# Load order, the first chunk's loop order and the query splits of a cross-attention kernel

**Profile.** The page is one execution under the profiler, slowest core; times in us unless marked ns, Lnnn a source line. Parts: engine busy times, 40 slices in busy tenths (PEclk is TensorE's granted clock), DMA queues, the critical chain, the costliest instruction groups (busy, mean ns, idle before and its releaser), DMA issues.

```text
span 330.2 us, 6048 instructions; the slowest of 8 cores (326.6 to 330.2 us)
## 1 busy us (share of the span) xinstructions
PE 312.0 (94%) x2404; PEld 231.2 (70%) x2404; DVE 205.4 (62%) x273; ACT 190.7 (58%) x368; POOL 137.1 (42%) x106
## 2 busy tenths in 40 slices
PE   3689979999999999999999999999999999999995
PEld 3688969999998987655665665655655565676674
DVE  2349895405667998667766776777767665640053
ACT  4256583416731136677675876867856767965610
POOL 2000160110330113675576377466475746746600
PEclk9899999999999999999999999999999999999999
DMA  6996959999065000494791991982995806945733
GB/s 154 242 289 210 285 144 305 235 240 297 4 170 120 0 0 2 87 187 108 134 211 34 173 195 30 190 174 54 170 242 130 168 0 125 198 127 111 145 126 130
DMA packets 22635, 49.07 MB, mean 149 GB/s; under 512 B 2768, under 2 KB 12496, under 8 KB 22608
## 3 DMA queue, kind: packets, MB, share of 16 engines
q1 hardware_dynamic: 18000, 31.92, 35.8%
q0 software_dynamic: 4608, 16.78, 27.8%
HBM read 23.82 MB, written 3.15 MB: 82 GB/s over the span
## 4 chain that ended last, share of the span: by engine, by line
PE 78%; DMA 9%; ACT 4%; DVE 3%; POOL 2%; SPq 1%; issue 1%; ACTq 0%; POOLq 0%
PE first L938 17%; PE bank L951 15%; PE bank L965 15%; PE first L998 7%; DMA wq_raw<-in_wq 6%; PE bank L979 5%; PE bank L860 5%; PE bank L850 4%; PE first L860 3%; PE bank L862 2%; POOL chunk L426 2%; ACT probs L597 2%; PE first L850 2%; DMA ctx_raw<-in_ctxT 2%; DMA k_stack<-keys 2%; PE first L862 1%
## 5 line engine op out<-in xcount | busy, mean ns | idle before, releaser
L716 DVE TENSOR_REDUCE part_max<-first 128x1 f32<-128x804 f32 x128 | 122.1, 987 | 35.7 <-PE first L938 34.1
L597 ACT ACTIVATE probs<-bank 128x512 f32<-128x512 f32 (+1 forms) x208 | 110.2, 599 | 46.5 <-PE bank L951 38.3
L938 PE MATMUL first<-k_stack,q_stack 96*128 96x402 f32 x256 | 73.8, 370 | 1.1 <-DMA k_stack<-keys 0.8
L951 PE MATMUL bank<-q_stack,k_stack 128*128 128x512 f32 (+1 forms) x208 | 72.4, 412 | 2.3 <-ACT probs L597 2.3
L452 POOL TENSOR_TENSOR run_sum<-probs 128x1024 f32<-128x1024 f32 x24 | 59.6, 2484 | 32.6 <-ACT probs L597 32.5
L938 PEld LDWEIGHTS first<-k_stack,q_stack 96*128 96x128 f32 x256 | 42.2, 189 | 26.7 <-DVE part_max L716 14.0
L965 PE MATMUL bank<-probs,values 128*32 128x256 f32 (+1 forms) x832 | 53.2, 384 | 0.0
L951 PEld LDWEIGHTS bank<-q_stack,k_stack 128*128 128x128 f32 (+1 forms) x208 | 37.9, 185 | 15.7 <-ACT probs L597 11.3
L450 POOL DMA_DIRECT2D run_sum<-probs x32 | 27.7, 867 | 40.7 <-DMA run_sum<-probs 32.0
L965 PEld LDWEIGHTS bank<-probs,values 128*32 128x32 f32 (+1 forms) x832 | 23.0, 109 | 23.2 <-ACT probs L597 8.3
L820 PE MATMUL first<-x_parts,chunk 128*128 128x256 f32 x192 | 28.8, 313 | 9.6 <-ACT chunk L485 5.2
(11 more groups left out here) (85 smaller groups left out, 334.8 us busy)
## 6 DMA issues: line engine op xcount, KB each, us to landing
run_sum<-probs POOLq DMA_DIRECT2D x32, 512.0 KB, 5.6
k_stack<-keys SPq DMA_DIRECT2D x24, 201.0 KB, 4.4
wq_raw<-in_wq SPq DMA_DIRECT2D x7, 512.0 KB, 10.4
ctx_raw<-in_ctxT SPq DMA_DIRECT2D x16, 192.0 KB, 7.6
q_stack<-q_scr SPq DMA_DIRECT2D x24, 128.0 KB, 4.3
wo_raw<-in_wo SPq DMA_DIRECT2D x5, 512.0 KB, 5.2
wq_raw<-in_wkv SPq DMA_DIRECT2D x8, 256.0 KB, 4.2
ctx_raw<-in_ctxT SPq DMA_DIRECT2D x16, 128.0 KB, 4.3
```

Source lines behind the costliest of these rows:

```text
L597: nc.scalar.activation(probs[0:rows, t, h * BANK:(h + 1) * BANK], second[j % NSB][0:rows, :], ACT.Exp, scale=SCALE).then_inc(exp_done, 1)
L716: nc.vector.tensor_reduce(part_max[:, u, half:half + 1], first[:, 2 * half:2 * half + 2, 0:CH], AX.XY, ALU.max).then_inc(first_read, 1)
L938: last = nc.tensor.matmul(first[:, c, 0:CH], q_stack[n % NS][0:S3, u * P:(u + 1) * P], k_stack[n % NS][0:S3, c * CH:(c + 1) * CH], start=T ...
L951: nc.tensor.matmul(second[j % NSB][0:rows_of(kt), :], k_stack[n % NS][:, kt * P:kt * P + rows_of(kt)], q_stack[n % NS][:, h * BANK:(h + 1) ...
```

**Timings so far.**

| | before |
|---|---|
| time, median of 3 (us) | 332.36 (332.3 to 333.21) |
| profiled execution: time / span (us) | 332.36 / 330.2 |
| spans of the 8 cores (us) | 326.6 to 330.2 |
| TensorE busy (us, share) | 312.0, 94% |
| VectorE busy | 205.4, 62% |
| ScalarE busy | 190.7, 58% |
| GpSimd busy | 137.1, 42% |
| data moved in the second 8.3 us | 242 GB/s |

**Computes.**

```python
def _lora_linear(x, W, A, B):
    return x @ W + SCALING * (x @ A @ B)        # SCALING 2.0, rank 16
q = _lora_linear(hidden_states, Wq, Aq, Bq)     # (4, 512, 1024)
k = _lora_linear(traces, Wk, Ak, Bk)            # (4, 1601, 256)
v = _lora_linear(traces, Wv, Av, Bv)
k = jnp.repeat(k, 4, axis=1)
v = jnp.repeat(v, 4, axis=1)
scores = jnp.einsum('bhqd,bhtd->bhqt', q, k) / jnp.sqrt(HD)   # HD 32
attn = jax.nn.softmax(scores, axis=-1)
context = jnp.einsum('bhqt,bhtd->bhqd', attn, v)
return hidden_states + _lora_linear(context, Wo, Ao, Bo)
```

**Modification.** The low-rank inputs are loaded and split behind the seventh block of Wq, and the fold inputs behind the eighth. The fold products, of which seven stood between the query products, now stand there three times; the fourth follows the low-rank product of the queries and the others come one by one in the first chunk. The first chunk's context is loaded in turn with the key and value weights. The first chunk is computed with the contraction as the outer loop, its values five steps behind its keys. The query banks are copied and split one by one among the folds. GpSimd splits four of the first chunk's blocks instead of five. The loads of Wo, of the third chunk and of the fourth chunk change their places, the third Wo block is loaded behind the stacked keys, and the first scores begin eight steps, not four, into the late chunks.

```diff
--- before.py
+++ after.py
@@ -122,14 +122,17 @@
 FIRST_KEYS = K_UNIT[NC - 1, 0] + 1
 
 
-FOLDS_BEFORE = {(6, 0): (0, 1), (6, 4): (2,), (7, None): (3,), (7, 0): (4,), (7, 4): (5,), (KT, 0): (6,)}
-CTX_ON_POOL = 5
-CTX_BEHIND = {3: (0,), 4: (1,), 5: (2, 3), 6: (4, 5), 7: (6, 7)}
-XA_AFTER = 3
+LORA_AT, FOLD_AT = 6, KT - 1
+FOLDS_BEFORE = {(7, 2): (0,), (7, 6): (1,), (KT, 0): (2,)}
+FOLDS_AHEAD = 4
+CTX_ON_POOL = 4
+QUERIES_FROM = 2
+VALUES_BEHIND = 5
+WO_AMONG_VALUES = 2
 V_ORDER = [*range(NT - 2), NT - 1, NT - 2]
 V_FIRST = STARTS[LATE]
 LATE_STEPS = [(None, k) for k in range(KT)] + [(i, k) for i in range(V_FIRST, NT - 1) for k in range(KT)]
-NO_PAIRS = 4
+NO_PAIRS = KT
 V_STEPS = ((0, 1, 2), (3, 4, 5), (6, 7))
 assert KEY_ORDER[-1] == V_ORDER[-1]
 
@@ -334,34 +337,27 @@
                         sp.dma_start(wq_raw[:, 0, wq_piece(i)], wq[0:P, wq_piece(i)]).then_inc(wq_piece_loaded[i], 16)
                 else:
                     sp.dma_start(wq_raw[:, k % WQ_RAW, :], wq[k * P:(k + 1) * P, :]).then_inc(wq_loaded[k % WQ_RAW], 16)
-                if k == 2:
+                if k == LORA_AT:
                     load_lora(aq, bq)
-                if k == 3:
+                if k == FOLD_AT:
                     sp.dma_start(fold_a_raw[:, :], fold_a_in).then_inc(fold_loaded, 16)
                     sp.dma_start(fold_b_raw[:, :], fold_b_in).then_inc(fold_loaded, 16)
             for k in range(KT):
                 sp.wait_ge(wq_lo, wq_split(KT - WQ_RAW + k // 2))
                 sp.dma_start(wkv_raw[:, k, :], wkv_in[k * P:(k + 1) * P, :]).then_inc(wkv_loaded[k], 16)
-            for c in (0, 1):
+                load_ctx(0, k)
+            for c in (1, 2):
                 for k in range(KT):
                     load_ctx(c, k)
             for i in range(KT // 2):
                 sp.wait_ge(q_lo, i + 1)
                 sp.dma_start(q_scr[2 * i * P:2 * (i + 1) * P, :, :].rearrange("(m p) c q -> p m c q", p=P),
                              queries[:, 2 * i:2 * i + 2, :, :].bitcast(F32)).then_inc(q_stored, 16)
-            for k in range(KT):
-                load_ctx(2, k)
-            sp.wait_ge(q_ready, KT // 2)
-            load_lora(ao, bo)
-
             def load_wo(j):
                 if j >= 2:
                     sp.wait_ge(wo_lo[j - 2], 1)
                 sp.dma_start(wo_raw_of(j), wo[j * P:(j + 1) * P, :]).then_inc(wo_loaded[j % 2], 16)
 
-            for j in range(2):
-                load_wo(j)
-
             def stack_keys(n):
 
                 s, m, at = n % NS, n // GM, n % GM * HD
@@ -376,19 +372,22 @@
                     sp.dma_start(q_stack[n % NS][r * HD:(r + 1) * HD, :].bitcast(F32).rearrange("d (h q) -> d h q", h=GH),
                                  by_row[:, part]).then_inc(q_stacked[n % NS], 16)
 
+            for k in range(KT):
+                load_ctx(LATE, k)
+            load_lora(ao, bo)
             sp.wait_ge(q_stored, KT // 2 * 16)
             sp.wait_ge(wkv_lo, KT)
             for n in range(NS):
                 stack_queries(n)
             for k in range(KT):
-                load_ctx(LATE, k)
-            for k in range(KT):
                 load_ctx(NC - 1, k)
-            for j in range(2, WO_EARLY):
+            for j in range(WO_AMONG_VALUES):
                 load_wo(j)
             sp.wait_ge(k_lo, FIRST_KEYS)
             for n in range(NS):
                 stack_keys(n)
+            for j in range(WO_AMONG_VALUES, WO_EARLY):
+                load_wo(j)
             sp.wait_ge(v_ready, NT)
             for n in range(NKV):
                 for j, (at, _) in WO_AT.items():
@@ -519,10 +518,9 @@
                 act.wait_ge(wkv_summed, k + 1)
                 nc.scalar.activation(wkv[:, k, 0, :], wkv_raw[:, k, :], ACT.Copy).then_inc(wkv_hi, 1)
 
-            def copy_queries():
-                for i in range(KT // 2):
-                    act.wait_ge(q_ready, i + 1)
-                    nc.scalar.activation(q_pair(0, i), by_query_tile(q_bank[i]), ACT.Copy).then_inc(q_hi, 1)
+            def copy_queries(i):
+                act.wait_ge(q_ready, i + 1)
+                nc.scalar.activation(q_pair(0, i), by_query_tile(q_bank[i]), ACT.Copy).then_inc(q_hi, 1)
 
             def copy_keys(c, m):
                 t0, w = STARTS[c] * P, WIDTHS[c]
@@ -554,17 +552,16 @@
 
             for k in range(KT):
                 split_wq(k)
-                if k == 3:
+                if k == LORA_AT:
                     split_lora(0)
-                if k == 5:
+                if k == FOLD_AT:
                     split_fold()
+            copy_xa(0, xa_bank)
             for k in range(KT):
                 split_wkv(k)
-                if k == XA_AFTER:
-                    copy_xa(0, xa_bank)
-                for j in CTX_BEHIND.get(k, ()):
-                    split_ctx(0, j)
-            copy_queries()
+                split_ctx(0, k)
+                if 0 <= k - QUERIES_FROM < KT // 2:
+                    copy_queries(k - QUERIES_FROM)
             for c in range(LATE):
                 for k in range(KT):
                     split_ctx(c + 1, k)
@@ -577,10 +574,12 @@
             split_lora(1)
             for i, (c, m) in enumerate(K_ORDER[LATE * MK:]):
                 copy_keys(c, m)
-                if i < WO_EARLY:
+                if i < WO_AMONG_VALUES:
                     wo_high(i)
             for i in range(V_FIRST, NT - 2):
                 copy_values(i)
+                if i == V_FIRST:
+                    wo_high(WO_AMONG_VALUES)
 
             def exp(n, t):
                 rows = rows_of(KEY_ORDER[t])
@@ -697,11 +696,10 @@
                 nc.vector.tensor_tensor(wkv[:, k, 1, :], wkv_raw[:, k, :], wkv[:, k, 0, :].bitcast(F32),
                                         ALU.subtract).then_inc(wkv_lo, 1)
 
-            def low_queries():
-                for i in range(KT // 2):
-                    dve.wait_ge(q_hi, i + 1)
-                    nc.vector.tensor_tensor(q_pair(1, i), by_query_tile(q_bank[i]), q_pair(0, i).bitcast(F32),
-                                            ALU.subtract).then_inc(q_lo, 1)
+            def low_queries(i):
+                dve.wait_ge(q_hi, i + 1)
+                nc.vector.tensor_tensor(q_pair(1, i), by_query_tile(q_bank[i]), q_pair(0, i).bitcast(F32),
+                                        ALU.subtract).then_inc(q_lo, 1)
 
             def low_keys(c, m):
                 t0, w = STARTS[c] * P, WIDTHS[c]
@@ -762,20 +760,20 @@
 
             for k in range(KT):
                 split_wq(k)
-                if k == 3:
+                if k == LORA_AT:
                     split_lora(0)
-                if k == 5:
+                if k == FOLD_AT:
                     split_fold()
+            low_xa(0, xa_bank)
             fold(0)
             for k in range(KT):
                 if k + 1 < KT:
                     fold(k + 1)
-                if k == XA_AFTER:
-                    low_xa(0, xa_bank)
                 split_wkv(k)
-            for k in range(CTX_ON_POOL, KT):
-                split_ctx(0, k)
-            low_queries()
+                if k >= CTX_ON_POOL:
+                    split_ctx(0, k)
+                if 0 <= k - QUERIES_FROM < KT // 2:
+                    low_queries(k - QUERIES_FROM)
             for c in range(LATE):
                 for k in range(KT):
                     split_ctx(c + 1, k)
@@ -786,13 +784,15 @@
             split_lora(1)
             for i, (c, m) in enumerate(K_ORDER[LATE * MK:-1]):
                 low_keys(c, m)
-                if i < WO_EARLY:
+                if i < WO_AMONG_VALUES:
                     wo_low(i)
             for i in range(len(LATE_STEPS)):
                 for p in late_pairs(i):
                     read_pair(p)
                 if i == KT - 1:
                     low_keys(*K_ORDER[-1])
+                if i == 2 * KT + NO_PAIRS // 2:
+                    wo_low(WO_AMONG_VALUES)
             for n in range(NKV):
                 for t in range(NT):
                     if n >= 1 and t in RECIP_SLOTS:
@@ -889,7 +889,7 @@
                                         lora_xa[:, :], start=False, stop=True, skip_group_check=True)
                 if m % 2:
                     last.then_inc(q_ready, 1)
-            fold_product(KT - 1)
+            fold_product(FOLDS_AHEAD - 1)
 
 
             copied = {0: (q_lo, 1), 1: (q_lo, 2), 2: (q_lo, 3), 3: (q_lo, 4), 4: (xa_lo, 1),
@@ -915,7 +915,16 @@
                 v_product(i, k)
 
 
-            for c in range(LATE):
+            for k in range(KT + VALUES_BEHIND):
+                if k < KT:
+                    for m in range(MK):
+                        keys_of(0, m, k)
+                if k + FOLDS_AHEAD < KT:
+                    fold_product(k + FOLDS_AHEAD)
+                if k >= VALUES_BEHIND:
+                    for i in range(ENDS[0]):
+                        values_of(i, k - VALUES_BEHIND)
+            for c in range(1, LATE):
                 for m in range(MK):
```

**Estimate beforehand.** The prediction took TensorE as the bound, busy 312.0 of 330.2 us, so only its idle time can be won. Terms 0.7 + 0.6 + 0.1 = 1.4 us gave 330.9 us, range 328.8 to 332.8.

**Effect.** Faster: a run takes 0.57% less time than it did.

| | before | after |
|---|---|---|
| median of 5 (us) | 332.36 (331.65 to 333.21) | 330.52 (330.04 to 331.35) |
| ratio to before | | 0.9943, 95% interval 0.992 to 0.9967 |
| spans of the 8 cores, profiled execution (us) | 326.6 to 330.2 | 327.0 to 328.7 |

The account below looks back on a forecast made before the run.

Parts of the forecast that it names:

- the query phase and the first chunk together: Up to the second chunk: 1.0 us from earlier Wq blocks and the first-chunk gap together give 0.7 us.
- The load order: First Wq loads: 450 KB of low-rank inputs leave the queue, at most 1.9 us, of which 1.0 us is taken.
- the next term: TensorE's 1.7 us idle from 40 to 50 us; counted with the load order's 1.0 us as 0.7 us.
- The first chunk: VectorE's chain starts near 37.5 us, 15.2 us plus 1.5 us waits; chunk ends near 61.6 us, before 62.0.
- The wait for the stacked keys: First scores wait 0.59 us; starting four steps later returns 0.6 us, one Wo load less before stacking perhaps 0.1.
- The way to the other side: VectorE's later chain isn't covered by the values; first chunk ends at 64 us, kernel 334.0 us; chance of slower 0.13.
- Nothing behind 120 us changes: After 120 us of the kernel: nothing changes on TensorE.

Follow-up runs that it names:

- the late part as before: Kernel after, with the third Wo block loaded and split among the keys and the first scores begun at four steps: 331.51 us, ratio 0.9962.

**Why the prediction was right in the sum and wrong in its terms.**

The forecast was 330.9 us, 1.4 us less than before; 330.52 us were measured, 1.8 us less. The direction and the size held, but the parts did not add up the way it said. It gave 0.7 us to the query phase and the first chunk together and 0.7 us to the first scores. On the latest core the first part brought 2.4 us up to the start of the second chunk (61.9 to 59.5 us), and the second lost 0.6 us again up to the second scores (124.6 to 122.8 us). One part was too small by 1.7 us and the other too large by 1.3 us; that they nearly cancel was luck.

**The main cause.** The gain comes from the order of the first loads, and it shows only together with the new loops of the first chunk. About 1.0 MB of low-rank and fold inputs used to be loaded next to the first blocks of Wq. Loaded behind them, the query phase ended 3.5 us earlier on the mean of the cores. With these loads alone put back it ended 0.8 us earlier, which is about what four fold products that left it take, at 0.25 us each in the chain of waits. That kernel took 332.63 us, as long as the kernel before (ratio 1.0009). Issued early from GpSimd's queue instead, they did no better, 333.44 us: it is the transfers, and not the slots in which SyncE issues them, that delay the Wq blocks, whose median landing was 7.5 us after their issue with the loads late, 10.0 us with them early, and 8.9 us with them on the other queue.

**The load order was mis-sized.** The forecast gave it at most 1.9 us, from the 450 KB of the low-rank inputs alone, and took 1.0, shared with the next term as 0.7 us together. It left the 0.6 MB of fold inputs out of the sum. Measured by putting the loads back, it is worth 2.2 us (ratios 1.0009 and 0.9943). The forecast looked at one wait, that for the second block. But the inputs delayed several blocks in a row: on core 0 TensorE waited 4.4 us in three waits for their splits between 10 and 40 us before, and 0.6 us in one after. It also took one core for all. Before, the cores ended the query phase between 38.3 and 42.2 us, after between 35.3 and 37.7 us, and the metric is the slowest core. That they end closer together does not come from the load order: with the loads put back the cores were within 2.1 us (37.9 to 40.0 us).

**The first chunk.** The forecast said that the folds, moved into the last Wq block, would make VectorE's chain of folds and splits start near 37.5 us, last some 16.5 us, and stand ahead of 7.5 us of TensorE's work, so that nearly all of the earlier query phase is given back. The mechanism was right: from the last low-rank product of the queries to the second chunk the kernel after needs 22.3 us on the mean, the kernel before 19.5, and VectorE is busy for 10.00 of 10 us in the middle of it. The numbers: on core 0 the chain ran from 34.4 to 50.4 us, 16.0 us long, and the second chunk began 9.0 us behind it. The start was 3 us too late in the forecast, because the query phase was; the tail was 1.5 us too short, because TensorE ran behind the chain: it took up the last step of the keys at 52.1 us, 1.7 us behind the last split. The net of both terms is 0.6 us on the mean of the cores, near the forecast, but 2.4 us on the latest core (61.9 to 59.5), which sets the time.

**The loop order earns nothing by itself, but carries the rest.** With TensorE's old loops in the first chunk and all else changed, the kernel took 336.43 us, 5.9 us more. The folds come late now, and only the outer contraction gives TensorE work while VectorE makes the weights. About 4 us, an estimate made before the run from the durations in the trace, are the keys and values that then stand behind the chain instead of beside it; the rest goes with a granted clock of 0.50, the lower level, to which TensorE fell on all eight cores while it waited for split after split. No run separates the two.

**The wait for the stacked keys: the step that failed.** The forecast gave 0.6 us to the later start of the first scores and 0.1 us to the Wo block that no longer goes ahead of the stacking. With the start put back alone the kernel took 330.9 us, no difference that can be measured, and no such wait came back on any core. With the third Wo block loaded and split among the keys as well, as before, it took 331.51 us, and waits of 0.8 to 2.5 us were there again on all eight. So the place of the Wo block is what removes the wait and the start is not. The forecast had also read this wait on one core, where it was 0.59 us; on cores 3 and 4 of the kernel before it was 2.2 and 2.5 us. Core 4:

```profile
PE first L938 <- DMA k_stack<-keys: 2.5, 1, 2.5
```

These two cores needed 65.8 and 64.5 us from the second chunk to the second scores, the other six 62.3 to 63.1. They had begun the second chunk early, so they were not the latest in that execution. Part of the gain came back as a cost: the block is now split between VectorE's reads of the first scores, 1.23 us, and TensorE waits 0.6 to 1.5 us for the reads behind it on all eight cores. From the second chunk to the second scores the mean core needs 63.2 us instead of 63.4: 0.2 us, where the forecast had 0.7. By the times the place of the block is worth 0.6 us, with intervals that overlap.

**The way to the other side** was that the late chain would end the first chunk at 64 us. The kernel after stays clear of it at 59.5 us on the latest core. The two kernels that undo one half of the change each reach that region: 63.1 us with the loads back, 64.9 us with the loops back.

**Nothing behind 120 us changes**, as forecast: from the first of the second scores to the last output product all kernels need 202.0 us. Some 0.3 of the 1.8 us lie outside the traced spans, which the forecast did not consider and no run explains.

What stays open: how the 2.9 us by which the first chunk grew on the mean divide. Four fold products moved into it are some 1 us. Three cores ran part of the chunk at a lower clock and needed 1.4 us more each, 0.5 us on the mean of eight; in the kernel before no core did. That leaves some 1.4 us. Beginning the folds earlier did not recover them: VectorE's chain then began 2.5 us earlier on core 0 and ended 0.3 us later, as TensorE stopped for the fold inputs and VectorE then waited for TensorE, and the kernel took 332.11 us. Open too is what the query splits among the folds, the one block that GpSimd gave up and the new places of the other loads are worth, as no run undid one of them alone.

**What to carry to other kernels.**

Load first what the first consumer needs, and do not expect another queue to make an early load free: 1.0 MB of inputs that nobody needed for 20 us cost 2 us of a tensor-bound kernel from either queue. A change of loop order that hides a late chain and a change of load order that makes it late are one change; here the kernel without the first lost 4 us against the kernel before, and the kernel without the second gained nothing. Before sizing a wait from one core, read it on all of them, since the slowest core is the time. And a phase that becomes shorter because its start moved later has gained nothing: compare where it ends.

**What the runs showed of the hardware.**

The granted clock of TensorE can fall with small gaps alone. In the kernel after, cores 2, 3 and 5 were granted 0.82 to 0.88 between 42 and 48 us and the other five 1.00 (the clock has two levels, 1.2 and 2.4 GHz, so the three ran part of the stretch at the lower one), with the same work and nearly the same busy time (4.37, 4.37 and 4.35 of 6 us against 4.26 to 4.36). These three needed 23.2 us for the first chunk and the others 21.8 to 21.9: 1.4 us, with no wait of more than 1.0 us in the stretch. These three had left the query phase at 35.3 to 36.2 us, and the latest core, at 37.7 us, kept its clock, so the metric does not show it here. It can: such a stretch of 1.3 to 1.5 us more appears on one to three cores in the profiled execution of four of the other kernels with the new loops, and with the loads early again and with the late part as before the latest core was one of them. Which cores it meets was not settled. The Trainium skill, "TensorE: Matmul & The Clock Gate", section "What's actually happening", says that the throttled clock is the default and that activity releases it; the trace agrees with the direction, 0.50 on core 4 with the old loops while TensorE waited for one split after another.

The cores of one program spread by themselves. With the low-rank and fold inputs early the second chunk began between 57.8 and 61.9 us in the kernel before, with them late between 57.5 and 59.5 us, so the earliest core gained 0.3 us and the latest 2.4 us. But in a kernel with the same late loads and only the first scores begun earlier it began between 57.1 and 60.5 us, so one execution of each does not tell how much of the spread the loads make.
